# A transformer layer on 8 cores: projections issued one unit ahead of their normalisation chain, and four score buffers in attention instead of two

## What was changed

In p1k and p2 the chain of a unit becomes a function that TensorE calls after the main matmuls of the next unit. In p2 the square of the last sums is taken of the scaled tile before the rotation, no longer of the rotated one. In p1k and p1r the projection's PSUM tile gets a second half, for which the value projection's tile is released. In p4 the scores have four buffers, the value matmuls follow three chunks behind, the broadcast of the reciprocals is issued behind the third score chunk of the next head, and the sums and the broadcast have one buffer each, not two.

```diff
-                    vps = SP.enter_context(nc.psum_tensor("p1_vps", [128, 2 * 512], F32))
+                    SPv = SP.enter_context(ExitStack())
+                    vps = SPv.enter_context(nc.psum_tensor("p1_vps", [128, 2 * 512], F32))
...
-                    kps = SP.enter_context(nc.psum_tensor("p1_kps", [128, 1024], F32))
+                    SPv.close()
+                    kps = SP.enter_context(nc.psum_tensor("p1_kps", [128, 2 * 1024], F32))
...
@@ graph projections (p1r), TensorE
-                                    if u >= 1:
-                                        tensor.wait_ge(rE.h, u)
-                                        tensor.wait_ge(rQ2.h, u)
+                                    if u >= 2:
+                                        tensor.wait_ge(rE.h, u - 1)
+                                        tensor.wait_ge(rQ2.h, u - 1)
+                                    po = (u % 2) * 1024
...
@@ query projection (p2), TensorE; p1k likewise
+                        def _post(tensor, u):
+                            tensor.wait_ge(cQ.h, u + 1)
+                            if u >= 1:
+                                tensor.wait_ge(cNX.h, 2 * u)
+                            for q4 in range(2):
+                                mm = tensor.matmul(
+                                    sums_ps[0:1, q4 * 512:(q4 + 1) * 512],
+                                    onesc[:, :], qsq[:, q4 * 512:(q4 + 1) * 512],
+                                    start=True, stop=True)
+                            mm.then_inc(cS.h, 1)
+                            cS.inc()
+                            tensor.wait_ge(cR.h, u + 1)
+                            if u >= 1:
+                                tensor.wait_ge(cF.h, u)
+                            for q4 in range(2):
+                                mm = tensor.matmul(
+                                    rot_ps[:, q4 * 512:(q4 + 1) * 512],
+                                    onesr[:, :], rs_row[0:1, q4 * 512:(q4 + 1) * 512],
+                                    start=True, stop=True)
+                            mm.then_inc(cB.h, 1)
...
+                            tensor.wait_ge(cH.h, u + 1)
...
+                            tensor.wait_ge(cN1.h, u + 1)
...
                                 mm.then_inc(cM.h, 1)
                                 cM.inc()
-                                tensor.wait_ge(cQ.h, u + 1)
                                 if u >= 1:
...
+                                    _post(tensor, u - 1)
+                            _post(tensor, len(qunits) - 1)
...
@@ p2, VectorE
                                 cH.inc()
+                                vector.drain()
+                                vector.wait_ge(cQ.h, u + 1)
+                                vector.tensor_tensor(qsq[:, :], qhat[:, :], qhat[:, :], ALU.mult).then_inc(cN1.h, 1)
+                                cN1.inc()
...
-                                vector.drain()
-                                vector.tensor_tensor(qsq[:, :], dq, dq, ALU.mult).then_inc(cN1.h, 1)
-                                cN1.inc()
...
@@ p2, ScalarE
                                 scalar.wait_ge(cM.h, u + 1)
+                                if u >= 1:
+                                    scalar.wait_ge(cNS.h, u)
...
@@ attention (p4)
-                sc_ps = SP.enter_context(nc.psum_tensor("p4_sc", [128, 2 * 512], F32))
+                sc_ps = SP.enter_context(nc.psum_tensor("p4_sc", [128, 4 * 512], F32))
...
-                sm_ps = SP.enter_context(nc.psum_tensor("p4_sm", [1, 2 * 512], F32))
-                rb_ps = SP.enter_context(nc.psum_tensor("p4_rb", [128, 2 * 512], F32))
+                sm_ps = SP.enter_context(nc.psum_tensor("p4_sm", [1, 512], F32))
+                rb_ps = SP.enter_context(nc.psum_tensor("p4_rb", [128, 512], F32))
...
-                                    if ich >= 2:
-                                        tensor.wait_ge(eEx.h, base_eEx + ich - 1)
-                                    po = (j % 2) * 512
+                                    if ich >= 4:
+                                        tensor.wait_ge(eEx.h, base_eEx + ich - 3)
+                                    po = (ich % 4) * 512
...
-                                    if j >= 1:
-                                        jj = j - 1
-                                        tensor.wait_ge(eEx.h, base_eEx + (ich - 1))
+                                    if j == 2 and h >= 1:
+                                        tensor.wait_ge(eSm.h, base_eSm + h)
+                                        mm = tensor.matmul(
+                                            rb_ps[:, 0:512], onesr[:, :],
+                                            recip[0:1, ((h - 1) % 2) * 512:
+                                                  ((h - 1) % 2) * 512 + 512],
+                                            start=True, stop=True)
+                                        mm.then_inc(eB2.h, 1)
+                                        eB2.inc()
+                                    if j >= 3:
+                                        jj = j - 3
+                                        tensor.wait_ge(eEx.h, base_eEx + hbase + jj + 1)
+                                        if jj == 0 and h >= 1:
+                                            tensor.wait_ge(eSm.h, base_eSm + h)
...
+                                for jj in range(max(0, nch - 3), nch):
+                                    tensor.wait_ge(eEx.h, base_eEx + hbase + jj + 1)
...
```

More of the change, by code:

```diff
@@ L342, in _, with _kpost @@
                                     bWk[oc % 2].inc(16)
+                            def _kpost(tensor, u):
+                                tensor.wait_ge(bQ.h, u + 1)
+                                if u >= 1:
+                                    tensor.wait_ge(bNX.h, u)
+                                for q4 in range(2):
+                                    mm = tensor.matmul(
+                                        sums_ps[0:1, q4 * 512:(q4 + 1) * 512],
+                                        onesc[:, :], ksq[:, q4 * 512:(q4 + 1) * 512],
+                                        start=True, stop=True)
+                                mm.then_inc(bS.h, 1)
+                                bS.inc()
+                                tensor.wait_ge(bR.h, u + 1)
+                                for q4 in range(2):
[3 more added lines that the diff above has]
+                                        start=True, stop=True)
+                                mm.then_inc(bB.h, 1)
+                                bB.inc()
+                                tensor.wait_ge(bH.h, u + 1)
+                                for q4 in range(2):
+                                    mm = tensor.matmul(
+                                        rot_ps[:, q4 * 512:(q4 + 1) * 512],
+                                        rtm[:, :], khat[:, q4 * 512:(q4 + 1) * 512],
+                                        start=True, stop=True)
+                                mm.then_inc(bO.h, 1)
+                                bO.inc()
+                                tensor.wait_ge(bN1.h, u + 1)
+                                for q4 in range(2):
+                                    mm = tensor.matmul(
+                                        sums_ps[0:1, q4 * 512:(q4 + 1) * 512],
+                                        onesc[:, :], ksq[:, q4 * 512:(q4 + 1) * 512],
+                                        start=True, stop=True)
+                                mm.then_inc(bNS.h, 1)
+                                bNS.inc()
                             @block.tensor
@@ L359, in _ @@
                                     bM.inc()
-                                    tensor.wait_ge(bQ.h, u + 1)
                                     if u >= 1:
[L362 to L391, removed]
@@ L392, in _ @@
-                                    mm.then_inc(bNS.h, 1)
-                                    bNS.inc()
+                                        _kpost(tensor, u - 1)
+                                _kpost(tensor, len(units) - 1)
                             @block.vector
@@ L1072, in _ @@
                                         tensor.matmul(
[L1073 removed]
+                                            sm_ps[0:1, 0:512],
                                             onesc[:, :], ptb[:, jj * 512:(jj + 1) * 512],
                                             start=(jj == 0), stop=False)
[L1076 to L1082 removed]
@@ L1095, in _ @@
-                                mm.then_inc(eB2.h, 1)
-                                eB2.inc()
+                                for jj in range(max(0, nch - 3), nch):
+                                    tensor.wait_ge(eEx.h, base_eEx + hbase + jj + 1)
+                                    if jj == 0 and h >= 1:
+                                        tensor.wait_ge(eSm.h, base_eSm + h)
+                                    mm = tensor.matmul(
```

(21 more changed lines are left out.)

88 lines of the change are left out of this document (54 added, 34 removed).

## The program it belongs to

```python
# per batch element: S = 2048 tokens, E = 2048, H = 16 heads, KVH = 4, D = 128
xn = layernorm(x)
q, k, v = xn @ Wq.T, xn @ Wk.T, xn @ Wv.T          # split into heads
q, k = rope(rms_norm(q), rms_norm(k))
Rq, Rk = xn @ Wrq.T, xn @ Wrk.T                    # 12 heads of rank 32
bias = einsum('bhsr,bhtr->bhst', Rq, Rk)           # heads 0-3 symmetrised, 12-15 none
bias = bias * graph_scale
scores = q @ k.T / sqrt(D) + bias                  # causal mask
attn = softmax(scores)
s = (attn @ v) @ Wo.T
u = (silu((xn @ gate_w.T) * gate_s) * ((xn @ up_w.T) * up_s))   # 5632 wide
g = silu((u @ down_w.T) * down_s)
return x + s * g
```

## Where the time went without the edit

| what | value |
|---|---|
| time of the two runs | 5517.06 and 5917.07 us (median 5717.06) |
| profiled execution | 5557.49 us, span of its slowest core 5555.9 us |
| spans of the 8 cores | 5490.7 to 5555.9 us |
| mean granted TensorE clock, slowest core | 0.764 |
| TensorE (matmul) busy | 4308.7 us, 78% of the span |
| ScalarE busy | 1029.7 us, 19% |
| VectorE busy | 816.6 us, 15% |

### One profiled run, no edit

One profiled execution on the slowest core, in us unless ns is written; L12 is line 12 of the kernel. 1 busy time (PEld: TensorE's weight loads), 2 busy tenths in 40 slices (PEclk: granted clock), 3 DMA queues, 4 the chain that ended last, 5 costly groups with the idle time before them and its releaser, 6 DMA issues. The chain is left out here.

```text
span 5555.9 us, 38353 instructions; the slowest of 8 cores (5490.7 to 5555.9 us)
## 1 busy us (share of the span) xinstructions
PE 4308.7 (78%) x14984; PEld 1531.6 (28%) x15274; DVE 816.6 (15%) x888; ACT 1029.7 (19%) x1310; POOL 315.7 (6%) x311
## 2 busy tenths in 40 slices
PE   2666455555899998889999985778788879996993
PEld 1222111111344443334444431111111111111433
DVE  7022122222100000000000000211101110101005
ACT  2110111111000000000000001333323333334112
POOL 0000000000111110011111000000000000000000
PEclk9879676676899999999999996555555565557886
DMA  3212311110677754467776444000000000002338
GB/s 122 42 12 33 81 18 20 23 21 15 63 76 76 76 67 77 77 76 76 76 76 67 77 77 115 9 22 6 9 18 5 4 20 3 4 3 62 38 36 294
DMA packets 546946, 287.85 MB, mean 52 GB/s; under 512 B 456787, under 2 KB 528468, under 8 KB 539732
## 3 DMA queue, kind: packets, MB, share of 16 engines
q0 software_dynamic: 498480, 162.55, 26.8%
q1 hardware_dynamic: 48292, 122.82, 6.4%
HBM read 397.53 MB, written 50.33 MB: 81 GB/s over the span
## 5 line engine op out<-in xcount | busy, mean ns | idle before, releaser
L827 PE MATMUL p_dps<-p_hfm,p_dwb 128*128 128x512 bf16 x2759 | 625.3, 387 | 87.8 <-ACT p_gout L845 60.0
L755 PE MATMUL p_gps<-xn_fm,p_gwb 128*128 128x512 bf16 x2760 | 621.9, 380 | 36.4 <-DMA p_uwb<-wu 33.4
L762 PE MATMUL p_ups<-xn_fm,p_uwb 128*128 128x512 bf16 x2760 | 618.5, 379 | 2.9
L1134 ACT ACTIVATE p_ptb<-p_sc,st_bnegb 128x512 bf16<-128x512 f32 x640 | 439.0, 689 | 801.4 <-DVE p_sc L1107 378.1
L827 PEld LDWEIGHTS p_dps<-p_hfm,p_dwb 128*128 128x128 bf16 x2816 | 278.5, 99 | 434.5 <-issue 120.5
L755 PEld LDWEIGHTS p_gps<-xn_fm,p_gwb 128*128 128x128 bf16 x2816 | 276.3, 98 | 369.1 <-issue 39.4
L1039 PE MATMUL p_sc<-p_qg,p_kfm 128*128 128x512 bf16 x607 | 348.6, 579 | 35.2 <-DMA p_qg<-sp_q 34.2
L762 PEld LDWEIGHTS p_ups<-xn_fm,p_uwb 128*128 128x128 bf16 x2816 | 275.4, 98 | 332.4
L1067 PE MATMUL p_o<-p_ptb,p_vsb 128*128 128x512 bf16 x558 | 319.4, 572 | 46.6 <-ACT p_ptb L1134 42.6
L788 DVE SCALAR_TENSOR_TENSOR p_hfm<-p_ups,c_ups,p_sg 128x1024 bf16<-128x1024 f32 x88 | 113.0, 1284 | 1498.8 <-ACT p_sg L777 1498.8
L1107 DVE TENSOR_TENSOR p_sc<-p_sc,p_masks 128x512 f32<-128x512 f32 x256 | 178.5, 699 | 1019.4 <-PE p_sc L1046 509.7
(11 more groups left out here) (133 smaller groups left out, 2290.7 us busy)
## 6 DMA issues: line engine op xcount, KB each, us to landing
p_gwb<-wg POOLq DMA_DIRECT2D x88, 512.0 KB, 6.3
p_uwb<-wu POOLq DMA_DIRECT2D x88, 512.0 KB, 8.0
p_dwb<-wd POOLq DMA_DIRECT2D x88, 512.0 KB, 5.9
p_xt<-x SPq DMA_DIRECT2D x32, 1024.0 KB, 7.6
y<-p_outb SPq DMA_DIRECT2D x16, 1024.0 KB, 10.5
p_wbuf<-wq POOLq DMA_DIRECT2D x16, 512.0 KB, 6.2
sp_q<-p_qout SPq DMA_DIRECT2D x64, 128.0 KB, 1.8
sp_g<-p_gout SPq DMA_DIRECT2D x32, 256.0 KB, 2.9
```

The source lines that it names most:

```text
L755: tensor.matmul(gps[:, po + q4 * 512:po + (q4 + 1) * 512], gw_[:, ec * 128:(ec + 1) * 128], xn_cols(ec, hh * 1024 + q4 * 512, 512), start= ...
L762: mm = tensor.matmul(ups[:, po + q4 * 512:po + (q4 + 1) * 512], uw_[:, ec * 128:(ec + 1) * 128], xn_cols(ec, hh * 1024 + q4 * 512, 512), s ...
L827: mm = tensor.matmul(dps[:, oc4 * 1024 + q4 * 512: oc4 * 1024 + (q4 + 1) * 512], wv_[:, oc4 * 128:(oc4 + 1) * 128], hfm[:, ic * 1024 + q4 ...
L1134: scalar.activation(ptb[:, j * 512:(j + 1) * 512], sc_ps[:, po:po + 512], AF.Exp, bias=bneg_b[:, col:col + 1]).then_inc(eEx.h, 1)
```

## Measured

The kernel now needs 9.0% less time.

| what | before | after |
|---|---|---|
| median of the executions | 5562.77 us (10) | 5082.87 us (11) |
| lowest and highest | 5517.06 and 5917.07 us | 5021.59 and 5491.67 us |
| ratio after to before | | 0.9105, 95% interval 0.9049 to 0.9161 |
| profiled execution, span of its slowest core | 5557.49 us, 5555.9 us | 5025.98 us, 5024.4 us |
| mean granted clock, slowest core | 0.764 | 0.807 |

A forecast was written before the change was run, and what follows sets the result against it. It took TensorE's in-order waits on the ScalarE and VectorE chain as the cost to cut, at unchanged clock: 190 + 11 + 150 = 350 us off the faster run of 5517 us gives 5170 us, range 5050 to 5300 us.

The forecast's parts named there:

- the end of the chain and the first square: Query projection: hiding the first square and running the last beside the rotation matmuls saves 6 us per unit, 190 us.
- 11 us for the first: Key projection: its last square is already early, so it gains only the first square, 8 times 1.4 us, 11 us.
- nothing for the second: Graph projections: they still wait for their square right behind the main matmuls and gain nothing.
- kept 40 of them: Attention: of 188 us idle before the broadcast (141.4) and the value matmuls (46.6), about 40 us stay.
- 0.5 us per head in the long groups and 2 us in the first: Attention: waits left because ScalarE reaches the next exponential only after copying the broadcast.
- The mechanism that it gave for the first group: Attention, first group: the mask queues behind VectorE's normalisation, leaving 2 us per head.
- 150 was forecast: Attention: deeper score buffers and the later broadcast win only TensorE's idle time, a gain of 150 us.
- no clock gain in heads with bias: Attention: dense stretches with bias stay at clock 0.50; it rises to 0.99 only in the last heads, without bias.
- a clock that stays up: If shorter gaps kept the clock up in all heads, the time could fall well below 5100 us.
- way to no gain: Single sums bank and later broadcast delay ScalarE's exponentials 3 us per head (190 us); with slower projection clock, 5560 us.
- Its other half: Same rival, projection: the clock falls with the new order as much as the waits shrink.

## Review

### Why the prediction was right, and which term it left out

The forecast was faster, 5170 us within 5050 to 5300 us. The median, 5082.87 us, lies in the range. There is some luck in that: the forecast was worked out from the faster run of the kernel before, 5517 us, and what stands beside that run is the fastest execution after, 5021.59 us, 28 us below the range. Direction and places were right, the size too small: 350 us were forecast and 489 us came on core 0. Of the 139 us more, 111 are busy time of TensorE in attention and some 44 busy time in the query projection: the same matmuls at a higher clock, which the forecast held constant. Idle time in attention came out some 20 us short of the forecast instead.

**The main cause.** TensorE bounds both stages and stood idle in a chain through ScalarE and VectorE, once per unit of the query projection and once per head of attention. In the query projection 233.5 us went (840.5 to 607.0 us). Taking the last square of the unrotated tile, alone, made the stage 675.6 us, 164.9 us less: TensorE's wait for that square went from 152.9 to 0.2 us. Issuing the next unit's main matmuls ahead of the chain brings the other 68.6 us, 45.3 us of it the wait for the first square. In attention 242.1 us went (1704.2 to 1462.1 us): with four score buffers and the value matmuls three chunks behind, but the broadcast of the reciprocals still at a head's own end, it took 1574.5 us, 129.7 us less, and moving the broadcast behind the next head's third score chunk took the other 112.4 us. Of the 242.1 us, 131 were idle time of TensorE, and 111 were busy time: the same matmuls took less time at a mean clock of 0.58 instead of 0.54.

**The query projection: mechanism right, term too small.** The prediction priced it at 6 us per unit, 190 us, from the end of the chain and the first square. The two waits for squares were 198.2 us and ended at 4.4 us, 194 us, near that sum. The other 40 us are, to within a few, busy time: TensorE's matmuls in the stage took 466.5 us before and 422.9 us after, at a mean clock of 0.69 and 0.76. With the early square alone they were 450.2 us and 0.74: with each pause that went the clock was higher, and the same work went faster. I had left the speed of the matmuls as it was.

**The key and graph projections: right.** Forecast was 11 us for the first, from its first square alone, and nothing for the second; the first became 16.1 us shorter and the second 2.0 us longer. In the graph projections TensorE still waits for its square right behind the main matmuls (38.7 us before and after), so a second half of the accumulator brings nothing: TensorE works in order, and a buffer helps only where the order lets it run ahead.

**Attention: the waits near, the clock wrong.** The prediction counted 188 us of idle time in two waits, before the broadcast and before a head's first value matmuls, and kept 40 of them. Its own prices for what stays, 0.5 us per head in the long groups and 2 us in the first, add up to 56 us over 48 and 16 heads, not 40. They were good prices: TensorE's wait for the first exponential of a head took 27.8 us in groups 1 to 3 and 33.5 in group 0, 61.3 together. The mechanism that it gave for the first group stands in the trace too: the mask of the next head runs only behind the normalisation on VectorE, which waits for the broadcast's copy (kernel after, core 0, a head of group 0; TensorE then waits 2.75 us).

```profile
3292.31 0.69 DVE L1157 TENSOR_TENSOR p_ogs<-p_o,p_rbsb 128x512 bf16<-128x512 f32 x1 [7.86 <-ACT p_rbsb L1195]
3292.91 2.48 DVE L1150 TENSOR_TENSOR p_sc<-p_sc,p_masks 128x512 f32<-128x512 f32 x4
...
3294.64 0.59 PE L1108 MATMUL p_o<-p_ptb,p_vsb 128*128 128x512 bf16 x1 [2.75 <-ACT p_ptb L1177]
```

Two things it didn't price nearly cancel: 34.7 us of the wait before the broadcast stayed, and a third wait of 40.2 us, for the last exponential of a head, which its rows didn't show, went. On core 0 the three waits were 223.6 us and became 96.0 us, a gain of 127.6 us where 150 was forecast. The step that failed is the sentence that there would be no clock gain in heads with bias, because dense stretches there stood at 0.50. TensorE's busy time in attention fell by 111 us for the same matmuls, 85 us of it in the heads with bias, where the clock rose from 0.500 to about 0.55. The prediction named a clock that stays up as a way to a time well below 5100 us, but tied it to shorter gaps.

**Why the clock rose in attention.** In the heads with bias, not mainly because the gaps closed. With the broadcast put back at the head's end the gaps of 2.2 us were there again, and the clock in heads with one bias matmul per chunk still was 0.541. The rise goes with what stands in the stream. The bias matmuls use 32 of the array's 128 rows. With the lag of three chunks, eight value and sum matmuls stand in a row at a head's end without one of them, and there the clock goes from 0.50 to 1.00, for about 3.5 us in one head of the last group. Over 44 heads with bias it rose 28 times with eight in a row in the kernel after, 27 times with eight and the broadcast at the head's end, 13 times with a lag of two and six in a row, at the same idle time, and never in the kernel before, with four; nor did it rise there when only the broadcast was moved behind the next head's second score chunk. (In the heads without bias that move alone took the clock from 0.72 to 0.77, so without a 32-row matmul in the stream the pauses do count, as in the query projection.) The kernel before with bias matmuls of 128 rows, another computation with the same matmuls and columns, took 1309.3 us in attention against 1704.2, at clocks of 0.81 to 0.86 in those heads; an estimated 115 us of that are matmuls that started closer together at the same clock, and the rest is the clock. Closing the gap had another part: with the broadcast at the head's end 59 of the 91 us at 1.00 fell on the gap, and with the late broadcast TensorE worked in 91 of 99 us. The evidence against a clock gain had been read one step too far: "busy all the time and still at 0.50" held for that mix of matmuls, and the change altered the mix.

The Trainium skill, page "TensorE: Matmul & The Clock Gate", section "What's actually happening", has the default state throttled, with recent activity of the engine releasing it. Read as the busy time that a profile shows, this case's traces don't agree: at 100% busy the granted clock was 0.50 for tens of microseconds in heads with bias, and 1.00 at 82% busy once the bias matmuls had their full height. That busy time is a loose measure, since it also reads 100% where matmuls start 0.54 us apart that start 0.40 to 0.43 us apart with the full height.

**The rival that didn't come.** The prediction's way to no gain had ScalarE held back by the single sums buffer and the late broadcast, 3 us per head. ScalarE does reach the first exponential of a head only after copying the broadcast, and TensorE's wait for it grew from 42.3 to 61.3 us, 0.3 us per head and not 3: three or four score chunks are computed ahead of it and cover most of the delay. With a lag of one chunk and the late broadcast that wait was 130.3 us, and attention only 37 us shorter. The rival was real and the depth bought it off. Its other half, a clock in the query projection that falls as the waits shrink, went the opposite way: 0.69 to 0.76.

**What stays open.** Whether eight or six matmuls stand in a row at a head's end (lags of three and two, both with the broadcast at the head's own end) doesn't show in the ratios, 0.9327 and 0.9336, whose intervals overlap; the difference is read from stage times (1574.5 and 1598.0 us), waits and clock of one profiled execution each. The opposite corner, the gap closed without the run of full-height matmuls, wasn't tried, so a small part of the clock in attention (0.541 to 0.55) may still be the gap's. That the height of the bias matmuls is what the clock followed is an inference: the lags show that the length of the stretch without them counts, at equal gaps and equal buffers, but the one run that changed the height itself also changed the spacing of the matmuls.

### What to carry to other kernels

Before you double a buffer, look at what an engine that works in order waits for next: a square taken from an earlier tile of the chain gave 164.9 us here, more than twice the 68.6 us that issuing the units in another order added to it, and a broadcast moved into the next iteration pays only when enough work stands ahead of the first consumer of the next result. Price an idle gap together with the clock: in the stretches with matmuls of 32 rows TensorE stood at half clock though the profile had it fully busy, and a change that alters the mix of matmuls can be worth about as much through the clock as through the waits (111 us of busy time against 131 of idle time in attention). And look at where the high clock falls: on a gap it is worth nothing.

### What I had not expected of the hardware

- Within a run of eight matmuls without a 32-row one the granted clock went from 0.50 to 1.00; in one head of the last group it stayed there for about 3.5 us, through the next head's 32-row bias matmuls, and then fell.
- In the output projection of the kernel before, in which TensorE is busy all the time, two cores of one die (4 and 5) were granted 0.81 and took 295 and 289 us where core 0 took 249.6 us at 1.00. In the kernel after all eight cores ran this stage at 1.00 and took 249 to 254 us. The Trainium skill, page "TensorE: Matmul & The Clock Gate", section "Seeing it yourself", tells of a peak-current limit that takes a whole die to 13/16 of the clock once three of its cores run dense matmuls. 13/16 is 0.8125, and the trace agrees with that value, 0.81. It doesn't agree on the rest: here two cores had it and their neighbours on the die, 6 and 7, ran the same stage at 1.00, and in the kernel after no core had it.
